# Gate weights loaded behind the first sample's loads, the columns of the other biases behind the first down projection, and the gate weight steps spread over three samples

## The chip, the cores and the metric

One Trainium2 chip, one core of it. The metric is the device time of one execution in microseconds (us); lower is better. The engines are TensorE (PE, matrix products), VectorE (DVE), ScalarE (ACT), GpSimd (POOL) and SyncE (SP, which here only issues DMAs). Each has its own queue of instructions and waits on semaphores. SBUF is the memory that the engines work in, PSUM the one that TensorE writes its products to.

## What is computed

There are 8 samples of 512 rows with 256 values. A sample picks one of eight profiles (down_w, down_b, up_w, up_b, ln_g, ln_b). The first stage is an adapter with a layer norm, the second a quantised gated feed-forward net whose weights are quantised in blocks of 32 values:

```python
z = jax.nn.relu(jnp.einsum('bsh,bhk->bsk', hidden, Wd) + bd)
y = hidden + jnp.einsum('bsk,bkh->bsh', z, Wu) + bu
mu = jnp.mean(y, axis=-1, keepdims=True)
var = jnp.mean(jnp.square(y - mu), axis=-1, keepdims=True)
c = (y - mu) * jax.lax.rsqrt(var + EPS) * g + b
...
x = act_qdq(x)
up = act_qdq(x @ lpbq_dequant(w_up).T)
gate = act_qdq(x @ lpbq_dequant(w_gate).T)
sig = fixed_qdq_u16(jax.nn.sigmoid(gate))
gate = act_qdq(gate * sig)
o = act_qdq(gate * up)
return o @ lpbq_dequant(w_down).T
```

Each `act_qdq` scales by the largest absolute value of the whole tensor, so each is a point at which all samples have to be there. `lpbq_dequant` divides each block of 32 weights by a scale, rounds, and multiplies by the scale.

## The kernel before

The change lies in the first stage, the adapter, which takes the first 57 us or so of the span. T is 8 (samples), H 256, K 128, P 128, Q 4 (groups of 128 rows of a sample). Everything is written out by hand: each engine has its own list of instructions in program order, and semaphores tie the lists together. No scheduler moves anything.

Per sample t the work of the stage goes round the engines:

- SP issues the loads: the profile's down weights (L370), up weights (L372), the rows x (L373), the bias row of the up projection, spread over all partitions (L374), and the turned x of the next sample (L376). The loads of the w_up and w_down weights stand behind those of samples 6 and 7 (L379). ScalarE's queue issues the turned x of sample 0 (L628) and the gate weights (L629, into `wnat[0]`, 768 KB) before anything else.
- TensorE makes the down projection (`project_down`, L1242), two matrix products of 512 columns, which the trace shows as four instructions.
- ScalarE adds the bias and takes the ReLU (`relu_z`, L599).
- TensorE makes the up projection (`project_up`, L1252), four products, eight instructions in the trace.
- VectorE adds x and the bias (L892). That sum of x and bias, `xb`, POOL has made before (`add_bias`, L448), from two buffers in turn.
- VectorE takes the statistics (L871, L874, L877, L878), POOL raises the variance to the power −1/2 (L470) and makes the shift (L473), and behind that POOL adds the bias for the sample two further on.
- ScalarE normalises (L624), TensorE transposes (L1263), ScalarE scales by g and adds b (L605), VectorE takes the largest absolute value (L809, from sample 3 on three samples late).

On ScalarE the ReLU of sample t+2 stands behind the normalising of sample t. ReLU, up projection and the add have two buffers each, so two samples are under way at a time.

Ahead of this, TensorE multiplies the identity by itself (`keep_clock`, L1231; `WARM[0]` is 10, and each such product is two instructions in the trace). Then it picks the samples' bias columns by small products of 8 rows by 8 columns (`columns`, L1278): first that of down_b, which the ReLU needs, then the four of ln_g and ln_b, for which it waits on `prow_in`. Behind the down projection of sample 0 stand two more products of the identity (`WARM_Z`).

VectorE quantises the gate weights ahead of its first add. `gate_weights(0)` takes the block scales (L809, L849, L850), `gate_weights(1)` divides and rounds to integers (L861), `gate_weights(2)` multiplies by the scales again (L864); the last two read two operands from SBUF. TensorE turns the result (L1309) behind the last sample's products. Of w_up and w_down POOL does the same in the next stage.

## Time and profile before

| | us |
|---|---|
| median of 3 runs | 338.02 (337.37 to 338.18) |
| the profiled execution | 338.12 |
| its span, first to last instruction | 336.3 |
| TensorE busy | 301.2 (90% of the span) |
| VectorE busy | 281.1 (84%) |
| ScalarE busy | 190.6 (57%) |
| POOL busy | 151.5 (45%) |

Times inside an execution count from the start of the span. The 1.8 us between the span and the execution's time lie around it. A row of the trace says when an instruction began, how long it took, its engine, its line, what it wrote and read, and how many it groups; in brackets how long the engine was idle before it and what ended that.

### The profile page before, as it was taken

Reading aid. Unit: us, or ns where it says so; the run is one execution under the profiler, and the core shown is the slowest. Engines: PE = TensorE matmul, PEld = TensorE weight load, DVE = VectorE, ACT = ScalarE, POOL = GpSimd, SP = SyncE. Lnnn points to the kernel's source line nnn. Section 1 sums busy time; section 2 is a strip of 40 time slices with the busy share of each in tenths; the row PEclk is TensorE's granted clock in tenths of the full one; section 3 lists DMA queues with packets and bytes.
Section 4 is the critical chain, followed back from the end, with each engine's and each line's share of the span. In section 5 each row is a group of like instructions: output and inputs, shape, how many; then the busy total and the mean of one; then the engine's idle time right before and its main releaser. Section 6 shows DMA issues by size and latency. Waiting matters only on the chain.

```text
span 336.3 us, 2916 instructions
## 1 busy us (share of the span) xinstructions
PE 301.2 (90%) x898; PEld 156.4 (47%) x898; DVE 281.1 (84%) x359; ACT 190.6 (57%) x199; POOL 151.5 (45%) x105
## 2 busy tenths in 40 slices
PE   7979998999999999999999999930079999999996
PEld 7646677444444445344444444410077444444443
DVE  1968998869689584988999989999999997999933
ACT  1049877132646455379999978899984720403100
POOL 0467763599999500033347009999785000000000
PEclk9999999999999999999999999995569999999999
DMA  7999800000000000004407100055753006133212
GB/s 257 340 379 384 300 1 3 0 0 0 0 2 0 0 1 0 0 2 187 187 16 311 47 0 0 1 204 213 265 194 125 0 24 228 43 129 108 82 43 95
DMA packets 14031, 35.06 MB, mean 104 GB/s; under 512 B 1321, under 2 KB 7233, under 8 KB 13249
## 3 DMA queue, kind: packets, MB, share of 16 engines
q1 hardware_dynamic: 13088, 33.58, 26.8%
q10 hardware_dynamic: 928, 1.31, 1.1%
q8 instruction: 6, 0.10, 0.1%
q14 instruction: 9, 0.07, 0.1%
HBM read 24.40 MB, written 10.49 MB: 104 GB/s over the span
## 4 chain that ended last, share of the span: by engine, by line
PE 68%; DVE 19%; issue 5%; ACT 4%; DMA 2%; POOL 1%; SPq 0%; DVEq 0%; ACTq 0%; POOLq 0%
PE ps L1343 28%; PE ps L1398 14%; PE ps L1469 9%; PE ps L1442 6%; PE ps L1242 4%; PE ps L1252 4%; DVE mx L809 3%; DVE gint L1099 2%; DVE wuT L1099 2%; ACT ps L763 2%; DVE gbuf L1170 2%; DMA gbuf<-in_L_cond_ln_b 2%; DVE gbuf L1147 2%; PE ps L1263 1%; DVE wuT L1133 1%
## 5 line engine op out<-in xcount | busy, mean ns | idle before, releaser
L1343 PE MATMUL ps<-ubuf,wuT 128*128 (+1 forms) x192 | 83.0, 593 | 0.0
L1343 PEld LDWEIGHTS ps<-ubuf,wuT 128*128 128x128 f32 x192 | 36.2, 190 | 45.2 <-issue 44.4
L1231 PE MATMUL ps<-ident 128*128 128x128 f32 x132 | 21.0, 325 | 24.8 <-DVE mx L1099 22.6
L809 DVE TENSOR_REDUCE mx<-ubuf 128x1 f32<-128x1024 f32 (+1 forms) x31 | 35.0, 1178 | 0.4 <-ACT ubuf L704 0.3
L809 DVE TENSOR_REDUCE mx<-gbuf 128x1 f32<-128x1536 f32 (+1 forms) x18 | 27.9, 1566 | 5.2 <-ACT gbuf L666 4.9
L1398 PE MATMUL ps<-ubuf,gbuf 128*128 128x512 f32 x72 | 32.0, 594 | 0.3 <-ACT gbuf L666 0.3
L1231 PEld LDWEIGHTS ps<-ident 128*128 128x128 f32 x132 | 19.8, 235 | 26.6 <-DVE mx L1099 23.0
L561 POOL TENSOR_SCALAR gbuf<-gbuf,sc 128x3072 int16<-128x3072 f32 (+1 forms) x9 | 22.9, 2544 | 17.8 <-DVE sc L829 17.0
L684 ACT ACTIVATE gbuf<-ps 128x512 f32<-128x512 f32 x36 | 21.5, 597 | 16.5 <-PE ps L1398 16.4
L704 ACT ACTIVATE ubuf<-ps 128x1024 f32<-128x1024 f32 x24 | 23.2, 1011 | 2.7 <-PE ps L1343 2.7
L1170 DVE SCALAR_TENSOR_TENSOR gbuf<-ps,sc,gbuf 128x512 f32<-128x512 f32 (+1 forms) x23 | 16.4, 723 | 9.5 <-PE ps L1469 9.5
L448 POOL TENSOR_TENSOR gbuf<-gbuf 128x1024 f32<-128x1024 f32 x8 | 18.9, 2365 | 11.3 <-DMA gbuf<-in_L_cond_up_b 11.3
L1398 PEld LDWEIGHTS ps<-ubuf,gbuf 128*128 128x128 f32 x72 | 13.5, 190 | 17.3 <-issue 15.8
L535 POOL TENSOR_SCALAR gint<-gbuf,sc 128x1536 int16<-128x1536 f32 (+1 forms) x3 | 5.9, 1976 | 34.8 <-DVE sc L829 29.1
L1343 PE MATMUL ps<-ubuf,gbuf 128*128 128x512 f32 x48 | 20.8, 594 | 0.7 <-DVE ubuf L933 0.7
L1442 PE MATMUL ps<-ubuf,wdT 128*128 128x512 f32 (+1 forms) x52 | 20.8, 561 | 0.4 <-ACT ubuf L776 0.4
L1398 PE MATMUL ps<-gbuf 128*128 128x512 f32 x48 | 20.9, 592 | 0.0
L1469 PE MATMUL ps<-gbuf 128*128 128x512 f32 (+1 forms) x48 | 19.0, 542 | 0.3 <-DVE gbuf L1170 0.3
L763 ACT ACTIVATE ps<-ubuf,sc 128x1536 int32<-128x1536 f32 x12 | 18.2, 1535 | 1.4 <-DVE mx L1099 1.0
L624 ACT ACTIVATE gbuf<-gbuf,ubuf 128x256 f32<-128x256 f32 x28 | 14.6, 590 | 7.7 <-POOL ubuf L473 7.7
L1252 PE MATMUL ps<-gbuf 128*128 128x256 f32 x64 | 16.1, 395 | 2.7 <-issue 1.6
L574 POOL TENSOR_SCALAR ubuf<-ubuf,sc 128x3072 int16<-128x3072 f32 (+1 forms) x7 | 17.2, 2462 | 2.6 <-ACT ps L763 2.4
(157 smaller groups left out, 580.8 us busy)
## 6 DMA issues: line engine op xcount, KB each, us to landing
up_spill<-ubuf SPq DMA_DIRECT2D x4, 1536.0 KB, 5.0
gbuf<-in_x SPq DMA_DIRECT2D x8, 512.0 KB, 8.2
ubuf<-in_x_turned SPq DMA_DIRECT2D x7, 512.0 KB, 8.8
ubuf<-up_spill SPq DMA_DIRECT2D x2, 1536.0 KB, 9.0
gbuf<-up_spill SPq DMA_DIRECT2D x4, 768.0 KB, 5.1
out<-gbuf SPq DMA_DIRECT2D x11, 256.0 KB, 2.0
gbuf<-in_x_turned SPq DMA_DIRECT2D x4, 512.0 KB, 4.1
gbuf<-in_x_turned SPq DMA_DIRECT2D x8, 256.0 KB, 3.4
```

What stands on the lines that cost most here:

```text
L561: pool.tensor_scalar(h16[:, 2 * TI * t + lo:2 * TI * t + hi], gtile(t)[:, lo:hi], col(K_H), -1.0, ALU.mult, ALU.mult)\
L684: act.activation(to[:, S * unit:S * (unit + 1)], ps[:, bank + unit, :], ACT.Copy).then_inc(gcopy_sb, 1)
L704: act.activation(ubuf[:, o:o + 2 * S], ps[:, 2 * q:2 * q + 2, :], ACT.Copy).then_inc(pair_sb, 1)
L763: act.activation(ua[n % 2].bitcast(I32), half_of(t, half), ACT.Abs, scale=col(K_U)).then_inc(uabs_ok, 1)
L809: return dve.tensor_reduce(o, i, axes, ALU.max, apply_absolute_value=True)
L1170: dve.scalar_tensor_tensor(to[:, lo:hi], ps[:, source, lo:hi], col(S_O), x[:, lo:hi], ALU.mult, ALU.add)\
L1231: pe.matmul(ps[:, bank, 0:P], ident[:, :], ident[:, :], start=k == 0, stop=k == n - 1)
L1252: ins = pe.matmul(ps[:, YB + 2 * (t % 2) + q // 2, H * (q % 2):H * (q % 2 + 1)], zT[t % 2][:, P * q:P * (q + 1)], wu[t], start=True, stop= ...
L1343: ins = pe.matmul(ps[:, j, :], wT[:, I * c + P * j:I * c + P * (j + 1)], ubuf[:, bass.ds(TE * position + S * c, S)], start=c == 0, stop=c ...
L1398: pe.matmul(ps[:, bank + unit, :], w, moving, start=fresh, stop=True, skip_group_check=not fresh).then_inc(gprod_ps, 1)
L1442: ins = pe.matmul(ps[:, 2 * s + c, a:b], wdT[:, H * j + P * c:H * j + P * (c + 1)], oq32[s][:, S * j + a:S * j + b], start=j == a == 0, st ...
L1469: ins = pe.matmul(ps[:, bank, lo:hi], weights[name](i), operand(p, name)[:, S * i + lo:S * i + hi], start=fresh and i == 0, stop=i == IC / ...
```

## The change

- The load of the gate weights leaves ScalarE's queue and goes to SP's, behind the four loads of sample 0 and ahead of the turned x of sample 1.
- `WARM[0]` is 5 in place of 10. Two products of the identity come behind the first column (`WARM_START`), the two behind the first down projection are gone (`WARM_Z`).
- The columns of ln_g and ln_b, with their wait, stand between the down and the up projection of sample 0.
- VectorE does only the block scales ahead of its first add. The division comes behind the statistics of sample 0; the multiplication is cut in two halves, behind the statistics of samples 1 and 2.

```diff
--- before.py
+++ after.py
@@ -51,8 +51,8 @@
     TOP_SIGMOID_AT, TOP_AT = 4, 3
 
 
-    WARM_Z = 2
-    WARM = (10, 4, 8, 5, 7)
+    WARM_START = 2
+    WARM = (5, 4, 8, 5, 7)
     WARM_PACED = ((2 * T - 5, 8), (2 * T - 3, 8), (2 * T - 2, 7), (2 * T - 1, 7))
 
     STAT_PARTS = [(t, t, 0, Q) for t in range(T - 1)] + [(T - 1, T - 1, 0, Q // 2), (T - 1, T, Q // 2, Q)]
@@ -372,6 +372,8 @@
                 sp.dma_start(wu[t], up_w[bass.ds(r, 1), :, :].rearrange("a k h -> k (a h)")).then_inc(wu_in[t], 16)
                 sp.dma_start(xs[t], x_t[t]).then_inc(x_in[t], 16)
                 sp.dma_start(bu[t], up_b[bass.ds(r, 1), :].to_broadcast([P, H])).then_inc(bu_in[t], 16)
+                if t == 0:
+                    sp.dma_start(*weight_rows(0, w_gate)).then_inc(wnat_in[0], 16)
                 if t + 1 < T:
                     sp.dma_start(xT[t + 1], x_turned[t + 1]).then_inc(xT_in[t + 1], 16)
                 for m, after, w in ((1, T - 2, w_up), (2, T - 1, w_down)):
@@ -626,7 +628,6 @@
                 ins.then_inc(yn_ok, 1)
 
             act.dma_start(xT[0], x_turned[0]).then_inc(xT_in[0], 16)
-            act.dma_start(*weight_rows(0, w_gate)).then_inc(wnat_in[0], 16)
             act.wait_ge(const_ok, 4)
             act.activation(topi[:, :], half_neg[:, 0:1], ACT.Sigmoid).then_inc(table_ok, 1)
             act.wait_ge(pcol_ps, 1)
@@ -854,6 +855,7 @@
             def gate_weights(step):
                 wide, whole, fine = (v.rearrange("p (n b) -> p n b", b=BLOCK) for v in (wnat[0], gint[:, 0, :], wdeq[0]))
                 ws, winv = (wscale[:, 0, k, :].rearrange("p (n a) -> p n a", a=1).to_broadcast([P, NB, BLOCK]) for k in (0, 1))
+                mid = NB // 2
                 if step == 0:
                     weight_scales(0)
                 if step == 1:
@@ -861,7 +863,10 @@
                     dve.tensor_tensor(whole, wide, winv, ALU.mult).then_inc(wwhole_ok, 1)
                 if step == 2:
                     dve.wait_ge(wwhole_ok, 1)
-                    dve.tensor_tensor(fine, whole, ws, ALU.mult).then_inc(wdeq_ok, 1)
+                    dve.tensor_tensor(fine[:, 0:mid], whole[:, 0:mid], ws[:, 0:mid], ALU.mult).then_inc(wwhole_ok, 1)
+                if step == 3:
+                    dve.wait_ge(wwhole_ok, 2)
+                    dve.tensor_tensor(fine[:, mid:NB], whole[:, mid:NB], ws[:, mid:NB], ALU.mult).then_inc(wdeq_ok, 1)
 
 
             def statistics(n):
@@ -881,8 +886,7 @@
                 dve.wait_ge(c_sb, HC * (t + 1))
                 reduce_abs(mx[:, t:t + 1], ubuf[:, TE * t:TE * (t + 1)]).then_inc(cmax_ok, 1)
 
-            for step in range(3):
-                gate_weights(step)
+            gate_weights(0)
             for t in range(T - 1):
                 s = t % 2
                 dve.wait_ge(y_ps, t + 1)
@@ -892,6 +896,8 @@
                 dve.tensor_tensor(ys[s], ps[:, YB + 2 * s:YB + 2 * s + 2, :].rearrange("p a n -> p (a n)"), xb[s], ALU.add).then_inc(y_sb, 1)
                 dve.wait_ge(y_sb, t + 1)
                 statistics(t)
+                if t < 3:
+                    gate_weights(t + 1)
                 if 3 <= t < T - 2:
                     take_cmax(t - 3)
                 if t == T - 3:
@@ -1282,10 +1288,10 @@
             pe.wait_ge(brow_in, 16)
             pe.wait_ge(hot_ok, 1)
             columns(0, 1, 7)
+            keep_clock(WARM_START)
+            project_down(0)
             pe.wait_ge(prow_in, 32)
             columns(1, NPC, 6)
-            project_down(0)
-            keep_clock(WARM_Z, bank=5)
             project_up(0)
             for t in range(1, T):
                 project_down(t)
```

SP's queue before, from its first DMA to the first load of sample 1:

```order
L363 DMA ids<-in_itok_B_6 8x8
L364 DMA gbuf<-in_L_cond_down_b 8x128
L365 DMA gbuf<-in_L_cond_ln_g 8x256
L366 DMA gbuf<-in_L_cond_ln_b 8x256
...
L370 DMA gbuf<-in_L_cond_down_w 128x2x128
L372 DMA gbuf<-in_L_cond_up_w 128x256
L373 DMA gbuf<-in_x 128x1024
...
L374 DMA gbuf<-in_L_cond_up_b 128x256
L376 DMA ubuf<-in_x_turned 128x1024
```

And now:

```order
L370 DMA gbuf<-in_L_cond_down_w 128x2x128
L372 DMA gbuf<-in_L_cond_up_w 128x256
L373 DMA gbuf<-in_x 128x1024
...
L374 DMA gbuf<-in_L_cond_up_b 128x256
L376 DMA ubuf<-in_L_ffn_w_gate 128x6x256
L378 DMA ubuf<-in_x_turned 128x1024
```

The gate weights now stand in one queue with the samples' loads, ahead of all those of sample 1.

TensorE before, from the warm-up to the down projection of sample 1 (`ident` is the identity, `hot` picks the profile):

```order
L1231 MATMUL ps<-ident 128x128 x10
L1278 MATMUL ps<-hot,gbuf 128x8 x5
L1242 MATMUL ps<-ubuf,gbuf 128x512 x2
L1231 MATMUL ps<-ident 128x128 x2
L1252 MATMUL ps<-gbuf 128x256 x4
L1242 MATMUL ps<-ubuf,gbuf 128x512 x2
```

And now:

```order
L1237 MATMUL ps<-ident 128x128 x5
L1284 MATMUL ps<-hot,gbuf 128x8
L1237 MATMUL ps<-ident 128x128 x2
L1248 MATMUL ps<-ubuf,gbuf 128x512 x2
L1284 MATMUL ps<-hot,gbuf 128x8 x4
L1258 MATMUL ps<-gbuf 128x256 x4
L1248 MATMUL ps<-ubuf,gbuf 128x512 x2
```

Four of the five column products moved from ahead of the first down projection to behind it.

VectorE before, from the gate weights' block scales to the end of sample 0's statistics:

```order
L809 TENSOR_REDUCE gbuf<-ubuf 128x48
L849 TENSOR_SCALAR gbuf<-gbuf 128x48
L850 RECIPROCAL gbuf<-gbuf 128x48
L861 TENSOR_TENSOR gint<-ubuf,gbuf 128x1536
L864 TENSOR_TENSOR ubuf<-gint,gbuf 128x1536
L892 TENSOR_TENSOR gbuf<-ps,gbuf 128x1024
L871 BN_STATS gbuf<-gbuf 128x6 x4
...
L878 TENSOR_SCALAR ubuf<-ubuf 128x4
```

And now, to the second step behind the statistics of sample 1 (L896 is the add):

```order
L810 TENSOR_REDUCE gbuf<-ubuf 128x48
L850 TENSOR_SCALAR gbuf<-gbuf 128x48
L851 RECIPROCAL gbuf<-gbuf 128x48
L896 TENSOR_TENSOR gbuf<-ps,gbuf 128x1024
L876 BN_STATS gbuf<-gbuf 128x6 x4
...
L883 TENSOR_SCALAR ubuf<-ubuf 128x4
L863 TENSOR_TENSOR gint<-ubuf,gbuf 128x1536
L896 TENSOR_TENSOR gbuf<-ps,gbuf 128x1024
...
L883 TENSOR_SCALAR ubuf<-ubuf 128x4
L866 TENSOR_TENSOR ubuf<-gint,gbuf 128x768
```

The two steps with two SBUF operands moved from ahead of the first add to behind the statistics.

## Rows read from the trace of the kernel before

**Rows 1.** Chain that ended last: start us, us, what held it, number of instructions.

```profile
1.87 5.10 DMA gbuf<-in_L_cond_ln_b
7.01 1.87 PE ps L1278 x8
8.88 3.71 PE ps L1242 x4
13.53 2.35 PE ps L1252 x8
15.88 1.73 PE ps L1242 x4
...
32.70 1.97 PE ps L1252 x8
...
37.30 1.98 PE ps L1252 x8
```

**Rows 2.** Timeline, 0 to 16 us: start, us, engine, line, what.

```profile
1.65 4.63 PE L1231 MATMUL ps<-ident 128*128 128x128 f32 x20 [1.65 <-POOL prof_i L440]
...
7.12 1.75 DVE L809 TENSOR_REDUCE gbuf<-ubuf 128x48 f32<-128x1536 f32 x1 [4.46 <-DMA ubuf<-in_L_ffn_w_gate]
...
9.61 1.76 DVE L861 TENSOR_TENSOR gint<-ubuf,gbuf 128x1536 int16<-128x1536 f32 x1
...
12.70 0.69 ACT L599 ACTIVATE gbuf<-ps,ubuf 128x512 f32<-128x512 f32 x1 [5.68 <-PE ps L1242]
...
15.92 1.22 DVE L892 TENSOR_TENSOR gbuf<-ps,gbuf 128x1024 f32<-128x1024 f32 x1 [0.66 <-PE ps L1252]
```

**Rows 3.** Timeline and DMA issues (last number: us to landing), first loads.

```profile
0.73 0.39 ACTq L628 DMA_DIRECT2D ubuf<-in_x_turned  x1
ubuf<-in_x_turned ACTq DMA_DIRECT2D x1, 512.0 KB, 3.3
3.23 0.43 SPq L370 DMA_DIRECT2D gbuf<-in_L_cond_down_w  x1
gbuf<-in_L_cond_down_w SPq DMA_DIRECT2D x1, 128.0 KB, 4.1
15.21 2.36 POOL L448 TENSOR_TENSOR gbuf<-gbuf 128x1024 f32<-128x1024 f32 x1 [1.57 <-DMA gbuf<-in_L_cond_up_b]
```

**Rows 4.** DMA, ScalarE's queue at 4.2 to 5.8 us; all at 10.3 to 13.

```profile
q10 hardware_dynamic: 544, 0.55, 99.3%
...
DMA packets 606, 1.01 MB, mean 373 GB/s; under 512 B 57, under 2 KB 431, under 8 KB 606
```

**Rows 5.** Timeline, sample 0 behind its statistics, to sample 2's add.

```profile
19.21 1.03 POOL L470 TENSOR_TENSOR ubuf<-ubuf 128x4 f32<-128x4 f32 x1 [1.64 <-DVE ubuf L878]
...
20.57 2.08 ACT L624 ACTIVATE gbuf<-gbuf,ubuf 128x256 f32<-128x256 f32 x4 [2.18 <-POOL ubuf L473]
...
25.32 1.23 DVE L892 TENSOR_TENSOR gbuf<-ps,gbuf 128x1024 f32<-128x1024 f32 x1 [1.57 <-PE ps L1252]
```

**Rows 6.** Timeline, and line 462 (min/median/max ns): VectorE and POOL side by side.

```profile
11.30 2.35 POOL L448 TENSOR_TENSOR gbuf<-gbuf 128x1024 f32<-128x1024 f32 x1 [9.70 <-DMA gbuf<-in_L_cond_up_b]
11.41 3.85 DVE L864 TENSOR_TENSOR ubuf<-gint,gbuf 128x1536 f32<-128x1536 int16 x1
...
97.57 2.52 DVE L975 CUSTOM_DVE_ANT_0 gbuf<-ubuf,gbuf 128x1536 f32<-128x1536 f32 x1
...
L462 POOL TENSOR_SCALAR ubuf<-ubuf x2: 1473/2162/2851, 80.1 to 98.6; 128x1536 f32<-128x1536 f32 x2
...
175.33 2.75 POOL L544 TENSOR_SCALAR ubuf<-gbuf 128x3072 uint16<-128x3072 f32 x1
...
177.25 0.83 DVE L1056 SCALAR_TENSOR_TENSOR mx<-top,topi 128x1 f32<-128x1 int32 x1
```

**Rows 7.** Timeline, what VectorE and POOL start behind sample 3's statistics.

```profile
33.04 1.21 DVE L809 TENSOR_REDUCE mx<-ubuf 128x1 f32<-128x1024 f32 x1
...
33.21 1.02 POOL L470 TENSOR_TENSOR ubuf<-ubuf 128x4 f32<-128x4 f32 x1 [0.98 <-DVE ubuf L878]
```

## The prediction

> **What bounds the kernel now.** I read the chain that ended last, from its start. One row shows a load of ln_b, [rows 1]; the engine after it is TensorE: eight matrix instructions for the columns of the other biases from 7.01 us, the down projection of sample 0 from 8.88, its up projection from 13.53. VectorE's add for sample 0 starts at 15.92 [rows 2]. So the first sample waits for ln_b and for columns that it doesn't need. The gate weights are ahead of it too: VectorE reduces them from 7.12 us [rows 2], but its work was done before TensorE's was, as the chain says.
>
> From sample 1 on the chain is again mostly TensorE, but what sets the pace is a ring of engines. For sample 0 [rows 2, 3]: add at 15.92, the power on POOL at 19.21, the normalising on ScalarE at 20.57, and behind that, on ScalarE, the ReLU of sample 2, whose up projection lets the add of sample 2 start at 25.32. Two such rings run side by side, even and odd samples, each 9.40 us a round: 4.65 from add to normalising, 4.75 from there to the add two samples on. A microsecond won at the first add reaches the end only if the ring keeps it. And late in the stage TensorE has little room: the up projections of samples 4 and 5 start at 32.70 and 37.30 [rows 1], 4.60 apart, the same as an up and a down projection and a set of transposes. So the add of sample 5 can't be nearer to that of sample 4 than 4.6 us, and the later of the two rings decides the end.
>
> **The start of sample 0.** Removed: 10 of 20 warm-up instructions, at 4.63 us for 20 [rows 2], so the warm-up ends near 3.9. Then come the first column (0.4 to 0.6 us) and two warm-up matmuls, 4 instructions at 0.22, so TensorE is free for the down projection near 5.3. It also needs its weights. Their load is issued at 3.23 us and took 4.1 us, to 7.33 [rows 4]. Low bound: the 512 KB of x_turned, issued at 0.73, landed in 3.3 us; less 384 KB at 373 GB/s [rows 5] that is 2.25 us for 128 KB, so 5.5. High bound: 7.33 as now. I take 5.5, because in the stretch from 4.2 to 5.8 us the queue that carries the gate weights had 99.3% of the DMA engines' time [rows 5], and that load is now behind the bias row of sample 0.
>
> The Trainium skill, "DMA: Bandwidth & Descriptors", section "Queues, rings and completion order", says that each DMA engine takes turns between the queues that have work. By that alone the sample's weights would have got half of the engines beside the gate weights, and the move would free little: the sum would then go by 7.33. The trace doesn't look like turns there.
>
> From 5.5: down projection 3.6 (8.88 to 12.6, at the slow level of the clock: 3.71 for the four instructions that take 1.73 later), the eight columns 1.8 (7.01 to 8.8), then the up projection [rows 1]. The columns are put where the ReLU, 0.69 us [rows 2], was waited for; they cost 1.1 more than it hides, but 1.8 no longer stand in front. The up projection begins near 10.9. It took 2.35 with its first instructions slow, 1.97 when all are at the fast level, and would take up to twice 1.97 when all are slow; TensorE rose from the 1.2 to the 2.4 GHz level after it had multiplied without a gap from 8.88 to about 14, and now the small columns stand in such a run. So the first add starts between 12.8 and 14.8; I take 13.5, which is **2.4 us earlier**. Bounds of the gain: 3.1 and 1.1; with weights at 7.33 it is 0.5 or nothing.
>
> VectorE must be there too: the scales of the gate weights stand ahead of the first add in its queue and now wait for a later load. The load has 1664 KB from the sample's first weights to its own end; from 4.7 us at 285 (below) to 373 GB/s that is 9.3 to 10.7, and the scales take 2.5 (7.12 to 9.61 [rows 2]): 11.8 to 13.2. Covered by TensorE, with 0.3 to spare at the late end.
>
> **The bias of sample 1.** POOL adds it when its row has landed: at 15.21 now, for 2.36 us [rows 4]. The bytes ahead of it are the same 3072 KB after x_turned of sample 0. Now they take from 4.03 to 15.07, 11.0 us or 285 GB/s. They would start 0.7 later (4.7, since the queue is empty until the sample's loads come): 15.7 at the same rate, 13.4 at 373 GB/s. I take 14.6; POOL is then at it from 14.7 to 17.1.
>
> **The gate weight steps.** Taken off from ahead of the first add: 1.76 us [rows 2] and 3.85 [rows 6]. They were covered by TensorE, so this alone gives nothing now, but would be late next: left where they are, they'd hold the first add until 17 or so. Put behind the statistics of samples 0, 1 and 2. The second step's 3.85 holds a wait: POOL's bias add began 0.11 us before it and ended at 13.65 [rows 6], which leaves 1.6 us of work until 15.26. So each half alone takes about 0.95, with its start.
>
> What counts is whom they hold. VectorE starts what follows the statistics before POOL's power starts: 33.04 against 33.21 [rows 7]. A step there has two SBUF operands, and such an instruction and POOL's exclude each other in both directions: the step above waited for POOL; POOL's line 462, of 1.47 us, took 2.85 behind VectorE's line 975 [rows 6]; and VectorE's one-element product at 177.25 took 0.83 us, until POOL's conversion was over [rows 6]. So the power of samples 0, 1 and 2 waits for the step, and normalising waits for the power.
>
> The Trainium skill, "SBUF — State Buffer", section "Who interferes with whom", has this as an exclusive lock that the second to issue waits for in full. By it the sum is the one below; without it, that of the first rival. No row of this trace has POOL's four-element power beside such an instruction, so that it is held is an inference.
>
> Sum for the even ring: statistics of sample 0 end at 13.5 + 3.2 = 16.7, but POOL has the port until 17.1. Step 1 runs 17.1 to 18.9. The power ends some 0.9 later (1.03 alone, its first part overlaps: line 462 ended 1.3 behind its blocker where it takes 1.47), 19.8; normalising starts at 20.1 against 20.57, **−0.5**. The add of sample 2 is then 0.5 early. Its step, 0.95, puts its power back by 0.95 + 0.9 − 1.1 = 0.75: sample 4's add is **0.25 late**. Odd ring: the add of sample 1 waits for step 1, 18.9 (−1.6); its step waits for POOL's bias add of sample 2, 20.1 to 22.5, and its power comes after both, 24.2; normalising is 0.6 to 0.7 early. The later ring decides, by TensorE's 4.6. Total **+0.3 us**. Nothing later in the program moves; the gate weights are turned only behind the last sample's products, so their later finish is covered.
>
> Against the profiled execution, 338.12 us with a span of 336.3, that is 338.4; against the median, 338.02, it is **338.3**. About 0.3%, 1.0 us, can be told from no change.
>
> **Range of this case.** Bias row at 15.7 instead of 14.6: +1.35. At 13.4, with the first add at 12.8: step 1 starts at 16.0, −0.8. First add at 14.8: +1.2. So 337.2 to 339.4.
>
> **Rivals.** *The power isn't held*, since it touches four elements. Then normalising of sample 0 starts at 18.6 or so, the add of sample 2 at 23.4 to 23.6 (VectorE is free from 18.9 + 3.2 + 1.0), and the whole even ring is 1.8 early; the odd one: add 1.6 early, held 0.2 by POOL, 1.4 early. Total −1.4: **336.6**. For it: the size of the operation; against it: the waits in [rows 6].
>
> *The first loads stay late*: the sample's weights land at 7.3 whatever stands in the queue. First add at 7.33 + 3.6 + 1.8 + 2.0 to 3.9 = 14.7 to 16.6, statistics end at 17.9 to 19.8; against 17.1 that is +0.8 to +2.7 on top of +0.3; middle **339.9**. It decides from a first add of 14.6 on. For it: the DMA rule above; against it: the 99.3%. The same side has the case that the slow clock lasts through the up projection and the down projection of sample 1, +1.2.
>
> *The change does only its first part*, neither POOL nor VectorE late: the 2.4 us of the first add reach the end, 335.6. Against it: the adds of samples 1 and 2 stand behind steps that had cover before.
>
> **How the numbers follow.** Forecast +0.3 with its own range: 0.62. Power not held: 0.18. Late loads or clock: 0.15. All of the first gain: 0.05. The forecast's range crosses the lower limit hardly and the upper one at its end (0.03), and the smallest late load stays within 1.0. Faster by over 0.3%: 0.22; within: 0.62; slower: 0.16. The range from 336.4 to 339.6 takes in the first rival and half of the second.
>
> **What the profile after would show.** Down projection of sample 0 near 5.5 and VectorE's first add near 13.5; scales done by then. POOL's power of sample 0 drawn out from 1.03 to about 2.6 us behind step 1, those of samples 1 and 2 to 1.8 or started late; normalising of sample 0 near 20.1; the up projections of samples 4 and 5 near 32.95 and 37.55, a quarter late. If the power keeps 1.03 us beside a step, the first rival has it. If the down projection starts at 7 or later, the second. The forecast would be wrong altogether if the loads of sample 2 or 3 became what POOL waits for.

## The result, and the profile after

| | before | after |
|---|---|---|
| median, us | 337.75 (337.37 to 338.18, 4 runs) | 341.08 (340.66 to 341.68, 4 runs) |
| the profiled execution, us | 338.12 | 341.68 |
| its span, us | 336.3 | 339.9 |

The ratio is 1.0087, with a 95% interval of 1.0063 to 1.0112. The kernel became 3.3 us slower; 338.3 had been forecast, with a range of 336.4 to 339.6. The time lies outside of the range.

One slip first: three groups of rows carry other numbers in the prediction than over the rows. What the prediction calls [rows 3] is the group headed Rows 5, its [rows 4] is Rows 3, and its [rows 5] is Rows 4. From here on a number is the one over the rows.

The timeline of the changed kernel, 5 to 39 us, as in Rows 2, 3, 5 and 6: start, us, engine, line, what.

```profile
5.62 3.01 PE L1248 MATMUL ps<-ubuf,gbuf 128*128 128x512 f32 x4
...
9.55 1.97 PE L1258 MATMUL ps<-gbuf 128*128 128x256 f32 x8
...
10.66 2.34 POOL L450 TENSOR_TENSOR gbuf<-gbuf 128x1024 f32<-128x1024 f32 x1 [9.06 <-DMA gbuf<-in_L_cond_up_b]
...
12.65 1.75 DVE L810 TENSOR_REDUCE gbuf<-ubuf 128x48 f32<-128x1536 f32 x1 [10.10 <-DMA ubuf<-in_L_ffn_w_gate]
...
14.42 3.54 PE L1248 MATMUL ps<-ubuf,gbuf 128*128 128x512 f32 x4 [2.90 <-DMA gbuf<-in_L_cond_down_w]
...
15.03 1.16 DVE L896 TENSOR_TENSOR gbuf<-ps,gbuf 128x1024 f32<-128x1024 f32 x1
...
17.15 2.34 POOL L450 TENSOR_TENSOR gbuf<-gbuf 128x1024 f32<-128x1024 f32 x1 [4.15 <-DMA gbuf<-in_L_cond_up_b]
...
17.95 1.58 DVE L882 TENSOR_SCALAR ubuf<-ubuf 128x4 f32<-128x4 f32 x1
...
19.51 1.75 DVE L863 TENSOR_TENSOR gint<-ubuf,gbuf 128x1536 int16<-128x1536 f32 x1
19.67 2.47 POOL L472 TENSOR_TENSOR ubuf<-ubuf 128x4 f32<-128x4 f32 x1 [0.18 <-DVE ubuf L883]
...
22.46 2.08 ACT L626 ACTIVATE gbuf<-gbuf,ubuf 128x256 f32<-128x256 f32 x4 [3.71 <-POOL ubuf L475]
...
24.74 0.95 DVE L866 TENSOR_TENSOR ubuf<-gint,gbuf 128x768 f32<-128x768 int16 x1
24.90 1.66 POOL L472 TENSOR_TENSOR ubuf<-ubuf 128x4 f32<-128x4 f32 x1 [0.18 <-DVE ubuf L883]
...
25.20 3.49 PE L1258 MATMUL ps<-gbuf 128*128 128x256 f32 x8 [2.63 <-issue]
...
28.73 1.23 DVE L896 TENSOR_TENSOR gbuf<-ps,gbuf 128x1024 f32<-128x1024 f32 x1 [3.05 <-PE ps L1258]
```

Read it from the top. TensorE starts the down projection of sample 0 at 5.62 and is done with the up projection at 11.5: the new start works. But VectorE idles for 10.10 us until the gate weights have landed, at 12.65. Its scales stand ahead of the first add, which starts at 15.03 (15.92 before). The loads of sample 1 stand behind the gate weights, so TensorE waits 2.90 us for the down weights and POOL gets the bias row at 17.15 (15.21 before). POOL's bias add then overlaps the end of the statistics of sample 0: VectorE's operation on four elements (L882), at 17.95, takes 1.58 us. Step 1 starts at 19.51, with POOL's power of sample 0 behind it, at 2.47 us in place of 1.03. Normalising starts at 22.46 (20.57 before), and TensorE's up projection for sample 2, after 2.63 us without work, takes 3.49 us in place of 1.97. The add of sample 2 is at 28.73, against 25.32: 3.4 us late. The first rounding of the next stage starts at 62.68 against 58.73, which is 3.95; the rest of the program gives back 0.35 of it (span +3.6).

The same in windows of the changed kernel: stretch, its length, busy time of PE, weight loads, VectorE, ScalarE and POOL, the granted clock, the DMA share, GB/s.

```profile
5.00:7.50 2.50, 2.50 (x7) 1.47 (x7) 0.00 (x0) 0.00 (x0) 0.00 (x0) 1.00 0.88 297
7.50:10.00 2.50, 2.50 (x13) 1.62 (x12) 0.00 (x0) 0.89 (x2) 0.00 (x0) 1.00 0.73 209
10.00:12.50 2.50, 1.53 (x8) 1.00 (x6) 0.00 (x0) 0.00 (x0) 1.84 (x1) 1.00 1.04 383
12.50:15.00 2.50, 0.58 (x1) 0.30 (x2) 2.28 (x3) 0.00 (x0) 0.50 (x1) 0.93 1.04 334
15.00:17.50 2.50, 2.50 (x4) 0.67 (x2) 2.46 (x6) 0.00 (x0) 0.35 (x1) 0.50 1.00 355
...
22.50:25.00 2.50, 0.08 (x1) 0.00 (x0) 2.47 (x11) 2.50 (x5) 2.32 (x2) 0.98 1.07 381
25.00:27.50 2.50, 2.29 (x6) 1.88 (x7) 0.68 (x1) 0.73 (x3) 2.42 (x3) 0.50 1.04 388
```

And of the kernel before:

```profile
5.00:7.50 2.50, 2.29 (x12) 1.97 (x10) 0.38 (x1) 0.18 (x1) 0.00 (x0) 1.00 1.09 378
7.50:10.00 2.50, 2.50 (x9) 1.96 (x10) 2.40 (x4) 0.00 (x0) 0.00 (x0) 1.00 0.63 218
...
15.00:17.50 2.50, 2.50 (x9) 1.19 (x7) 1.81 (x3) 0.00 (x0) 2.29 (x1) 1.00 1.03 382
```

The granted clock is 0.50, the 1.2 GHz level, from 15 to 17.5 us and again from 25 to 27.5, each time right behind a stretch in which TensorE had nothing to do (0.58 us busy of 2.5 ahead of the first, 0.08 ahead of the second). Before, it was 1.00 from 15 to 17.5. The Trainium skill, "TensorE: Matmul & The Clock Gate", Part 1, describes the lower level as the state that TensorE falls back to and that activity releases; these two windows agree. At the start the granted clock doesn't show the level: it reads 1.00 in all windows up to 12.5 us, while the down projection of sample 0 takes 3.01 us and the same instructions take 1.88 at 20.70. There the level is read from durations alone. The DMA rate from 5 to 7.5 is 297 GB/s in place of 378.

DMA issues of the changed kernel, from two windows (last number: us to landing); the first answers to the 4.1 in Rows 3:

```profile
gbuf<-in_L_cond_down_w SPq DMA_DIRECT2D x1, 128.0 KB, 2.2
```

```profile
ubuf<-in_L_ffn_w_gate SPq DMA_DIRECT2D x1, 768.0 KB, 7.4
gbuf<-in_L_cond_up_b SPq DMA_DIRECT2D x1, 128.0 KB, 5.7
```

### The profile page after: what moved, and what is told of

Read it like the earlier page. It is cut to its first block, busy times and chain, and to the rows that moved or that the text cites. A ratio compares the mean times of both kernels' runs of the same rounds, so it can differ in the third digit from the quotient of the medians.

```text
span 339.9 us, 2897 instructions
## 1 busy us (share of the span) xinstructions
PE 300.4 (88%) x888; PEld 154.5 (45%) x888; DVE 280.5 (83%) x360; ACT 190.7 (56%) x199; POOL 154.0 (45%) x105
## 4 chain that ended last, share of the span: by engine, by line
PE 66%; DVE 19%; issue 6%; ACT 4%; DMA 2%; SPq 2%; POOL 1%; DVEq 0%; ACTq 0%; POOLq 0%
PE ps L1349 27%; PE ps L1404 14%; PE ps L1475 8%; PE ps L1448 6%; PE ps L1258 3%; DVE mx L810 3%; PE ps L1248 3%; DVE gint L1105 2%; DVE wuT L1105 2%; DMA gbuf<-in_L_cond_down_w 2%; ACT ps L764 2%; DVE gbuf L1176 2%; DVE gbuf L1153 2%; PE ps L1269 1%; DVE wuT L1139 1%
## 5 line engine op out<-in xcount | busy, mean ns | idle before, releaser
L1237 PE MATMUL ps<-ident 128*128 128x128 f32 x122 | 19.1, 318 | 24.8 <-DVE mx L1105 22.6
L1404 PE MATMUL ps<-ubuf,gbuf 128*128 128x512 f32 x72 | 32.0, 594 | 0.3 <-ACT gbuf L667 0.3
L1237 PEld LDWEIGHTS ps<-ident 128*128 128x128 f32 x122 | 17.4, 226 | 25.7 <-DVE mx L1105 23.2
L450 POOL TENSOR_TENSOR gbuf<-gbuf 128x1024 f32<-128x1024 f32 x8 | 18.9, 2356 | 13.2 <-DMA gbuf<-in_L_cond_up_b 13.2
L1258 PE MATMUL ps<-gbuf 128*128 128x256 f32 x64 | 17.3, 417 | 4.8 <-issue 3.9
L1349 PE MATMUL ps<-ubuf,gbuf 128*128 128x512 f32 x48 | 20.8, 594 | 0.7 <-DVE ubuf L939 0.7
L1248 PE MATMUL ps<-ubuf,gbuf 128*128 128x512 f32 x32 | 17.8, 687 | 2.9 <-DMA gbuf<-in_L_cond_down_w 2.9
L764 ACT ACTIVATE ps<-ubuf,sc 128x1536 int32<-128x1536 f32 x12 | 18.2, 1535 | 1.4 <-DVE mx L1105 1.0
```

What stands on the lines that cost most here:

```text
L764: act.activation(ua[n % 2].bitcast(I32), half_of(t, half), ACT.Abs, scale=col(K_U)).then_inc(uabs_ok, 1)
L1237: pe.matmul(ps[:, bank, 0:P], ident[:, :], ident[:, :], start=k == 0, stop=k == n - 1)
L1248: ins = pe.matmul(ps[:, ZB + t % 2, :], wd[t][:, K * c:K * (c + 1)], xT[t][:, S * c:S * (c + 1)], start=c == 0, stop=c == HC - 1)
L1258: ins = pe.matmul(ps[:, YB + 2 * (t % 2) + q // 2, H * (q % 2):H * (q % 2 + 1)], zT[t % 2][:, P * q:P * (q + 1)], wu[t], start=True, stop= ...
L1349: ins = pe.matmul(ps[:, j, :], wT[:, I * c + P * j:I * c + P * (j + 1)], ubuf[:, bass.ds(TE * position + S * c, S)], start=c == 0, stop=c ...
L1404: pe.matmul(ps[:, bank + unit, :], w, moving, start=fresh, stop=True, skip_group_check=not fresh).then_inc(gprod_ps, 1)
```

## The experiments

There were three suspects: where the gate weights' **load** stands, the **hold** between VectorE's steps and POOL, and TensorE's **clock**. Every ratio is to the kernel before, run beside it. Beside these experiments its medians are 338.2 to 338.9 us, with single runs from 336.7 to 340.8; beside the changed kernel it was 337.75, and the changed kernel was not run again. So a share of the 0.87% below is good to about 0.3%. Fill products are products of the identity whose results nothing reads.

### One part of the change at a time

**e1: the changed kernel with the load back in its old place.**

```diff
-                if t == 0:
-                    sp.dma_start(*weight_rows(0, w_gate)).then_inc(wnat_in[0], 16)
...
+            act.dma_start(*weight_rows(0, w_gate)).then_inc(wnat_in[0], 16)
```

> The changed kernel with the gate weight load back at the head of ScalarE's queue. Theory 'loads' (the 3.3 us come mostly from the 768 KB standing in one queue ahead of sample 1's loads): the weights of sample 1 land near 12.9 us and not 14.4, POOL's bias add for sample 1 starts near 15.2 and not 17.15, TensorE has no gap of 2.9 us and stays fast; the add of sample 0 starts near 13.3 because the sample's own weights land at 7.3 again. What is left is the holding of POOL's power behind the steps: about +0.7 us, 338.5. Theory 'steps alone' (the whole loss is the steps between the samples): no gain from the load's place, 340 to 341.

Measured: 339.39 us, 1.0016 [0.9984, 1.0048], so the place of the load costs about 0.7% of the 0.87%. The ten runs lie between 337.7 and 341.5, and the profiled one, of 341.4, is among the slowest, so its trace doesn't show the gain. The loads come as expected: the reduction of the gate weights is at 6.69 and sample 1's bias add at 14.76. But the down projection of sample 0 waits for its weights until 7.26 and takes 3.75 us, so that the first add is at 16.36 and not near 13.3; the power of sample 0 takes 2.47 again.

**e2: of the change only TensorE's part** (`WARM`, `WARM_START`, the columns moved).

```diff
-    WARM_Z = 2
-    WARM = (10, 4, 8, 5, 7)
+    WARM_START = 2
+    WARM = (5, 4, 8, 5, 7)
...
+            keep_clock(WARM_START)
+            project_down(0)
...
-            project_down(0)
-            keep_clock(WARM_Z, bank=5)
```

> The kernel before with only TensorE's part of the change (shorter warm-up, columns of the other biases behind the first down projection). Both theories: the first add is then held by VectorE's gate weight steps, which end at 15.26 us, so it starts 0.6 us earlier at most; total 0 to -0.6 us, 337.3 to 337.8. If the clock suffers from the columns in the run (a third theory), TensorE is slow for sample 0 and 1 and the time is 338.5 or more.

Measured: 338.60 us, 0.9981 [0.9953, 1.0008]: no loss, and no gain that can be told. The down projection of sample 0 starts at 7.11 and is slow (3.75 us; with the whole warm-up, in e11, it takes 1.88); the first add is at 16.39. The 338.5 or more expected for a loss by the clock is met in microseconds, but not beside the kernel before, which ran at 338.9 here.

**e3: of the change only the load**, in SP's queue as in the changed kernel.

> The kernel before with only the gate weight load moved to SP's queue behind sample 0's loads; the steps stay ahead of the first add. The load lands near 12.6 us as in the changed kernel, the steps end between 18.5 and 21 us, so the first add is 3 to 5 us late and all of it reaches the end: 341 to 342.5. If the load's place were harmless, about 338 to 339.

Measured: 345.52 us, 1.0180 [1.0130, 1.0231]. It is the worst of all, because both large steps still stand ahead of the first add. VectorE and POOL in its timeline:

```profile
15.42 1.76 DVE L862 TENSOR_TENSOR gint<-ubuf,gbuf 128x1536 int16<-128x1536 f32 x1
...
16.80 2.58 POOL L450 TENSOR_TENSOR gbuf<-gbuf 128x1024 f32<-128x1024 f32 x1 [3.63 <-DMA gbuf<-in_L_cond_up_b]
17.21 3.79 DVE L865 TENSOR_TENSOR ubuf<-gint,gbuf 128x1536 f32<-128x1536 int16 x1
20.92 1.21 DVE L893 TENSOR_TENSOR gbuf<-ps,gbuf 128x1024 f32<-128x1024 f32 x1
```

The first add is at 20.92, 5 us late. The time is worse than the 342.5 expected, and the clock has a part in it: TensorE then waits 6.97 us for sample 2's ReLU, and its up projection takes 3.75 us. So the load's new place needs the spread steps: with them the whole change costs 0.87%, without them this part costs 1.8%.

**e4: of the change only the spread steps.**

```diff
-            for step in range(3):
-                gate_weights(step)
+            gate_weights(0)
...
+                if t < 3:
+                    gate_weights(t + 1)
```

> The kernel before with only the gate weight steps spread over samples 0 to 2. Theory 'port' (POOL's power can't read SBUF while a step with two SBUF operands runs): the first add stays at 15.9 us, the powers of samples 0, 1 and 2 take about 2.5, 1.7 and 1.7 us, and the even samples come out 1.45 + 0.65 us late: about +2.1 us, 339.9. If holding the power doesn't reach the end: within 0.5 us of the kernel before.

Measured: 340.94 us, 1.0045 [1.0017, 1.0073]. The first add comes at 13.15, 2.8 us earlier than before (15.9 had been expected), and the kernel is slower all the same. The early add isn't the steps' doing alone. TensorE's instructions up to there are those of the kernel before, and in this execution they are early and fast: the down projection of sample 0 starts at 7.39 and takes 1.98 us, against 8.81 and 3.78 in the timeline of the kernel before. The powers take 2.47, 1.66 and 1.66 us; TensorE then waits 3.80 us, and the up projection of sample 2 runs from 22.87 at the low level:

```profile
7.39 1.98 PE L1247 MATMUL ps<-ubuf,gbuf 128*128 128x512 f32 x4
...
22.87 3.49 PE L1257 MATMUL ps<-gbuf 128*128 128x256 f32 x8 [3.80 <-issue]
```

### The hold between VectorE and POOL

**e5: the changed kernel with the block scales in PSUM**, so that steps 1 and 2 read only one operand from SBUF.

```diff
+                    dve.tensor_copy(ps[:, 7, 128:128 + NB], wscale[:, m, 0, :])
+                    dve.reciprocal(ps[:, 7, 64:64 + NB], wscale[:, m, 0, :]).then_inc(wscale_ok, 1)
...
+                winv, wp = (ps[:, 7, o:o + NB].rearrange("p (n a) -> p n a", a=1).to_broadcast([P, NB, BLOCK]) for o in (64, 128))
...
-                    dve.tensor_tensor(fine[:, 0:mid], whole[:, 0:mid], ws[:, 0:mid], ALU.mult).then_inc(wwhole_ok, 1)
+                    dve.tensor_tensor(fine[:, 0:mid], whole[:, 0:mid], wp[:, 0:mid], ALU.mult).then_inc(wwhole_ok, 1)
```

The edit also adds two waits: VectorE's for the copy of the first column, ahead of writing the scales, and TensorE's for step 2, ahead of the first transposes.

> The changed kernel with the block scales of the gate weights written to PSUM, so that steps 1 and 2 (behind samples 0 and 1) have only one operand in SBUF; step 3 keeps two. Theory 'port': POOL's power takes 1.03 us again behind samples 0 and 1, not 2.47 and 1.66, and still 1.66 behind sample 2; normalising of samples 0 and 1 is 1.4 and 0.6 us earlier. With the shorter gap before the up projection of sample 2 the clock may hold too. Total 338 to 339.5. If the held power is not what costs, 341 as the changed kernel.

Measured: 339.58 us, 1.0027 [1.0001, 1.0054], so about 0.6% comes back. Step 1 and the power of sample 0 in its timeline, beside each other:

```profile
19.07 1.74 DVE L869 TENSOR_TENSOR gint<-ubuf,ps 128x1536 int16<-128x1536 f32 x1
19.24 1.03 POOL L472 TENSOR_TENSOR ubuf<-ubuf 128x4 f32<-128x4 f32 x1 [0.18 <-DVE ubuf L889]
```

The step takes what it took, but the power goes beside it in 1.03 us. The power of sample 2, whose step still reads two operands from SBUF, takes 1.66. So the hold is shown, and what ends it: an operand in PSUM. This is what the Trainium skill, "SBUF — State Buffer", section "Who interferes with whom", says of a VectorE instruction with two inputs in SBUF against one with a single input there.

**e7: the changed kernel with the gate weights' load behind sample 1's bias row, and the scales, the division and the first half of the multiplication one sample later each** (the scales behind the statistics of sample 0); the second half stays behind sample 2.

```diff
-                if t == 0:
+                if t == 1:
                     sp.dma_start(*weight_rows(0, w_gate)).then_inc(wnat_in[0], 16)
...
-            gate_weights(0)
...
-                    gate_weights(t + 1)
+                    gate_weights(t)
+                if t == 2:
+                    gate_weights(3)
```

> The changed kernel with the gate weight load one sample further back in SP's queue (behind the bias row of sample 1), the block scales behind the statistics of sample 0, the division behind those of sample 1, the whole multiplication behind those of sample 2. Theory 'loads': the first add isn't held by the gate weights and starts near 11.6 us, the down projection of sample 1 finds its loads and starts by 12.5, POOL's bias add for sample 1 starts by 13.5. Total 337 to 338.5. If only the number of steps between samples counts, 340 to 341.

Measured: 339.10 us, 1.0028 [1.0007, 1.0049], a gain of 0.6% but above the 338.5 expected. Now the first add is at 12.94 and sample 1's bias add at 14.70: with the load out of the way, both are where the prediction had wanted them (13.5 and 14.7) or earlier. The timeline also has the power once behind a reduction, with one SBUF operand, and once behind the division:

```profile
17.06 1.74 DVE L810 TENSOR_REDUCE gbuf<-ubuf 128x48 f32<-128x1536 f32 x1
17.23 1.03 POOL L472 TENSOR_TENSOR ubuf<-ubuf 128x4 f32<-128x4 f32 x1 [0.17 <-DVE ubuf L883]
...
23.04 1.75 DVE L863 TENSOR_TENSOR gint<-ubuf,gbuf 128x1536 int16<-128x1536 f32 x1
23.20 2.46 POOL L472 TENSOR_TENSOR ubuf<-ubuf 128x4 f32<-128x4 f32 x1 [0.18 <-DVE ubuf L883]
```

Two VectorE instructions of the same length, and the same power behind each: 1.03 against 2.46. The loads of sample 2 are what is late instead: its down projection starts at 18.63 after 1.56 us of waiting for the turned x, and its bias add waits until 20.67.

**e8: e7 with the division's scales in PSUM and 2 and 3 fill products** ahead of the up projections of samples 1 and 2.

> As e7_load_after_1, with the division's scales in PSUM (POOL's power of sample 1 not held) and 2 and 3 products of the identity ahead of the up projections of samples 1 and 2. By the theories loads, port and clock together the best of the lot: 336.5 to 337.5, faster than the kernel before.

Measured: 337.85 us, 0.9992 [0.9964, 1.0020]: level with the kernel before, and not below it as expected. The powers take 1.03, 1.02 and 1.66 us, the adds of samples 0 to 2 are at 13.06, 19.25 and 24.45, and TensorE's up projection of sample 2 at 21.45 takes 1.97. But the down projection of sample 1, which no fill precedes, is slow behind a wait of 1.94 us, at a granted clock of 0.50 from 12.5 to 15 us:

```profile
12.38 3.64 PE L1256 MATMUL ps<-ubuf,gbuf 128*128 128x512 f32 x4 [1.94 <-DMA gbuf<-in_L_cond_down_w]
```

### Where the load stands

**e9: the changed kernel with the gate weights ahead of sample 0's bias row in SP's queue.**

```diff
-                sp.dma_start(bu[t], up_b[bass.ds(r, 1), :].to_broadcast([P, H])).then_inc(bu_in[t], 16)
                 if t == 0:
                     sp.dma_start(*weight_rows(0, w_gate)).then_inc(wnat_in[0], 16)
+                sp.dma_start(bu[t], up_b[bass.ds(r, 1), :].to_broadcast([P, H])).then_inc(bu_in[t], 16)
```

> The changed kernel with the gate weight load one place further ahead in SP's queue, before the bias row of sample 0. Open is why the DMA engines move only 120 to 230 GB/s from 7.5 to 10 us in the changed kernel. Theory 'bias row' (the row that is spread over all partitions is what goes slowly): the slow stretch moves behind the gate weights, these land near 10 us instead of 12.6, the first add starts near 13 instead of 15.0 us; total 340 or less. Theory 'start of the queue' (the slow stretch comes whatever stands there): the gate weights land at 12 or later, total 341.

Measured: 340.24 us, 1.0060 [1.0035, 1.0086]. Its windows, for comparison with those of the changed kernel:

```profile
5.00:7.50 2.50, 2.50 (x6) 1.37 (x6) 0.00 (x0) 0.00 (x0) 0.00 (x0) 1.00 0.88 296
7.50:10.00 2.50, 2.50 (x6) 0.93 (x4) 0.00 (x0) 0.41 (x1) 0.00 (x0) 1.00 0.96 315
10.00:12.50 2.50, 2.50 (x10) 2.29 (x10) 1.91 (x2) 0.47 (x2) 0.18 (x1) 1.00 0.78 242
```

The slow stretch of the DMA engines moves with the bias row: 315 GB/s from 7.5 to 10 us in place of 209, and 242 in place of 383 in the stretch after that. The gate weights land 2.1 us earlier (the reduction is at 10.56). What that wins at the scales is lost again: POOL's bias add of sample 0 starts at 12.32 and holds VectorE's second scale operation, on 48 elements, which takes 2.36 us in place of 0.19:

```profile
12.35 2.36 DVE L850 TENSOR_SCALAR gbuf<-gbuf 128x48 f32<-128x48 f32 x1
```

TensorE ends its up projection of sample 0 just as late, at 15.0, since it runs slow from the start in this execution (3.75 us for the down projection, 3.78 for the up projection), and the first add is at 15.11, as without the swap. So the slow stretch goes with the bias row of sample 0. Why isn't shown. That the row is spread over 128 partitions can't be all: the rows of the later samples are spread in the same way, and from 17.5 us on the rate of the changed kernel stays at 378 to 405 GB/s, up to 32.5 us, in windows of 2.5.

**e10: the changed kernel with the gate weights in ScalarE's queue, behind its wait for the product of the first column**, so that they are issued as late as on SP but in a queue of their own.

> The changed kernel with the gate weight load issued on ScalarE's queue once the first column product is done, about 4.3 us. The sample's own weights then have the engines first, and the two queues share them. Theory 'one queue is slow': the engines are filled from both queues, the slow stretch is shorter, gate weights land near 9.5, sample 1's weights near 13 us; first add near 12.5; total 339 to 340, about as e1_load_back or a little better. If the bytes alone count: as the changed kernel, 341.

Measured: 341.81 us, 1.0090 [1.0058, 1.0121], no better than SP's queue. The two queues share the engines, 167 GB/s from 7.5 to 10 us, and the load takes 9.6 us instead of 7.4:

```profile
14.50 1.75 DVE L809 TENSOR_REDUCE gbuf<-ubuf 128x48 f32<-128x1536 f32 x1 [11.94 <-DMA ubuf<-in_L_ffn_w_gate]
```

So a queue of its own doesn't help a load that is issued beside the first sample's: the gate weights are 1.85 us later than in SP's queue, and sample 1's bias add, at 16.84, is 0.3 us earlier.

### TensorE's clock

**e6: e1 with 3 and 9 fill products** ahead of the up projections of samples 1 and 2.

```diff
+    FILL = {1: 3, 2: 9}
...
+                if t in FILL:
+                    if t == 1:
+                        pe.wait_ge(pcol_sb, 2)
+                    keep_clock(FILL[t])
                 project_up(t)
```

> The changed kernel with the load back on ScalarE's queue (as e1_load_back) plus products of the identity between down and up projection of samples 1 and 2 (3 and 9 of them), results unused, so that TensorE has no gap while it waits for the ReLU. Theory 'clock': the up projection of sample 2 takes 1.97 us and not 2.8 to 3.5, its add comes 4.75 us after the normalising of sample 0 in every run: 1 to 1.5 us less than e1_load_back where that was slow, about 338 and with less spread. If the clock is no part of the loss, 339.4 as e1_load_back.

Measured: 339.21 us, 1.0020 [0.9990, 1.0050], the same as e1. The up projection of sample 2 takes 1.97 us, from 23.57, but the time does not follow. This one tells little: e1's runs lie 3.8 us apart, and e6's 3. The profiled execution took 340.08 us with a span of 336.7, so 1.6 us more than usual of it lie outside of the program's first and last instruction; some runs of the kernel before have this too.

**e12: the changed kernel with fill products**: 11 ahead of the down projection of sample 1, 3 and 9 as in e6.

> The changed kernel with products of the identity, results unused, in TensorE's three gaps: 11 ahead of the down projection of sample 1, 3 and 9 ahead of the up projections of samples 1 and 2. Theory 'clock': the down projection of sample 1 takes 1.9 instead of 3.5 us and the up projection of sample 2 1.97 instead of 3.49; total 1.5 to 2 us less than the changed kernel, 339 to 339.5. If the clock is no part of the loss: 341.

Measured: 339.80 us, 1.0046 [1.0021, 1.0071], about 0.4% better than the changed kernel. The two projections that ran slow, in its timeline:

```profile
14.69 1.95 PE L1249 MATMUL ps<-ubuf,gbuf 128*128 128x512 f32 x4 [0.71 <-DMA gbuf<-in_L_cond_down_w]
...
24.79 1.96 PE L1259 MATMUL ps<-gbuf 128*128 128x256 f32 x8 [1.53 <-issue]
```

1.95 in place of 3.54, and 1.96 in place of 3.49. The first add (15.25) and the powers (2.47, 1.66, 1.66) stay as they were, and the add of sample 2 comes at 26.80, 1.9 us earlier: 1.5 by its projection and 0.4 because the bias add of sample 1 started at 16.73 in this execution. So the clock is a cause of its own, though the intervals of e12 and of the changed kernel touch.

**e11: e2 with all ten warm-up products** (`WARM = (10, ...)`).

> The kernel before with only the columns of the other biases moved behind the first down projection; the warm-up stays at 10 products, 2 more come behind the first column, so that TensorE is busy until the sample's weights land (7.3 us). The gate weights and their steps stay as before. By the theories together (no step behind the samples, no load ahead of sample 1, no gap at the start) the only version with no new wait: first add 1.5 to 2.5 us earlier, total -1 to -1.5 us, 336.8 to 337.3 beside 338.3. If VectorE's second step waits for POOL's bias add (3.85 us as before), the first add can't be earlier than 15.3: -0.5 us.

Measured: 339.24 us, 1.0010 [0.9981, 1.0039], runs from 337.1 to 341.0: no gain, where 0.5 to 1.5 us had been expected. Its timeline:

```profile
10.72 2.55 POOL L448 TENSOR_TENSOR gbuf<-gbuf 128x1024 f32<-128x1024 f32 x1 [9.12 <-DMA gbuf<-in_L_cond_up_b]
11.10 3.79 DVE L864 TENSOR_TENSOR ubuf<-gint,gbuf 128x1536 f32<-128x1536 int16 x1
...
17.93 1.22 DVE L892 TENSOR_TENSOR gbuf<-ps,gbuf 128x1024 f32<-128x1024 f32 x1
...
22.19 3.75 PE L1252 MATMUL ps<-gbuf 128*128 128x256 f32 x8 [3.14 <-issue]
...
25.98 1.23 DVE L892 TENSOR_TENSOR gbuf<-ps,gbuf 128x1024 f32<-128x1024 f32 x1 [4.18 <-PE ps L1252]
```

With the warm-up whole, the down projection of sample 0 takes 1.88 us, from 7.65, against 3.75 in e2. The add of sample 1 is 2.6 us earlier than before (17.93 against 20.53), and that of sample 2 is 0.7 later (25.98 against 25.32). Being early makes TensorE wait 3.14 us, the clock falls, and 1.8 us are lost at once.

### All together

**e13: e11 with 3 and 12 fill products** ahead of the up projections of samples 1 and 2.

> The kernel before with the columns of samples 1 to 3 moved to where the changed kernel computes them and the warming products of e11, plus identity products (3 and 12) on TensorE ahead of the up projections of samples 1 and 2, whose results nothing reads. The gate weights keep their place and their two steps. Theory (the early start of e11 is lost because TensorE waits about 2 us before the up projection of sample 2 and then runs it at the lower clock level, 3.7 us in place of 1.97): with the fill that projection takes 1.97 us again, the add of sample 2 ends by 24.3 and the kernel is 1 to 1.5 us faster than before, 337.0 to 337.5. Rival (the ring's own chain decides, or the later part of the program absorbs the gain): same as e11, 338 to 339.

Measured: 337.11 us (336.6 to 337.6), **0.9958 [0.9938, 0.9978]**. The projection and the add of sample 2:

```profile
22.47 1.97 PE L1253 MATMUL ps<-gbuf 128*128 128x256 f32 x8 [0.35 <-issue]
...
24.48 1.23 DVE L893 TENSOR_TENSOR gbuf<-ps,gbuf 128x1024 f32<-128x1024 f32 x1 [2.38 <-PE ps L1253]
```

The projection is back at 1.97 and the add 1.5 us earlier than in e11. It starts at 24.48 and ends at 25.71, where the expectation had its end by 24.3; the time is in the theory's range all the same, and the spread of the runs shrinks from 3.9 us to 1.0. In this execution VectorE's step 2 began just ahead of POOL's bias add (11.02 against 11.14), took 1.76 us, and it was POOL that was held, so the first add came at 15.08 behind POOL: whichever of the two is second waits.

**e14: e13 with the gate weights' scales in PSUM** for both steps, as in e5.

> The kernel of e13 with the scales of the gate weights written to PSUM in both steps, so that neither step waits for GpSimd's bias add. Theory (a VectorE operation whose operands are all in SBUF waits while GpSimd reads and writes SBUF): step 2, 3.79 us in e11, falls to about 1.8, the first add ends at 12.7 in place of 14.8, and the kernel is 1.5 to 2.3 us faster than before, about 336.3. Rival (with everything of sample 0 early, sample 1 waits for its bias row and nothing is gained over e13): 337.0 to 338.

Measured: 336.15 us (335.7 to 336.6), **0.9924 [0.9899, 0.9949]**. Step 2, behind the same bias add of POOL (10.70), and the first add:

```profile
11.05 1.75 DVE L871 TENSOR_TENSOR ubuf<-gint,ps 128x1536 f32<-128x1536 int16 x1
...
13.15 1.23 DVE L899 TENSOR_TENSOR gbuf<-ps,gbuf 128x1024 f32<-128x1024 f32 x1 [0.34 <-POOL gbuf L449]
```

3.79 us in e11, where POOL began first too (10.72 against 11.10), has become 1.75. The first add is at 13.15 to 14.38, and not over by 12.7 as expected: POOL's bias add, done at 13.05, is what ends last now. This version beats both kernels, and e13 by 1.0 us in the medians.

**e15: the changed kernel with all three causes taken away**: e1, e5 and the fill of e6.

> The changed kernel with all three suspected causes taken away at once: the load of the gate weights back at the head of ScalarE's queue, the scales of steps 1 and 2 in PSUM, and 3 and 9 identity products ahead of the up projections of samples 1 and 2. The steps stay spread over three samples and the columns stay moved. Theory (these three make up the whole loss of 3.3 us): the power of samples 0 to 2 takes 1.03 us, the up projection of sample 2 takes 1.97, and the kernel is 0.3 to 1 us faster than before, 337.3 to 338. Rival (something else that the change does costs too): still 339 or more.

Measured: 337.58 us, 0.9993 [0.9963, 1.0024]. The loss is gone: the three causes make it up, within the 0.3% to either side that the interval leaves. The power of sample 2, expected at 1.03 us, took 1.66, because step 3 still reads two operands from SBUF. The runs fall into two groups, seven from 336.8 to 338.0 and five from 339.5 to 341.0, and why is open; the profiled one, of 336.83, shows only the first.

**e16: the kernel before with only the fill of e13.**

> The kernel before with nothing changed but the identity products of e13 (3 and 12, results unused) ahead of the up projections of samples 1 and 2. Theory (e13's gain is the earlier start from the moved columns, which the fill only protects): the fill alone gives at most 0.3%, 337.9 to 338.8, and the adds of samples 0 to 2 stay near 15.9, 20.5 and 25.3. Rival (e13's gain is the fill's, since some executions of the kernel before lose time to the clock too): 337.1 to 337.5, as e13.

Measured: 337.32 us (336.8 to 339.4), 0.9986 [0.9961, 1.0011]. In ratio the fill alone gives 0.14%, as the theory has it; in microseconds it comes out below the theory's 337.9, and its adds (14.80, 18.56, 24.68) lie up to 2 us earlier than in the profile before. Here ln_b had landed by 6.58 and its columns took 1.05 us, against 7.01 and 1.87 in Rows 1. TensorE was done with the up projection of sample 0 at 13.9, and the first add waited for VectorE's step 2 (3.79 us, until 14.8). The intervals of e13 and e16 overlap, so how e13's 0.42% divides between columns and fill isn't settled.

**e17: the changed kernel with the fill of e12 and the scales of e5**, so that only the load's place is left.

> The changed kernel with the fill of e12 (11 identity products ahead of the down projection of sample 1, 3 and 9 ahead of the up projections of samples 1 and 2) and the scales in PSUM of e5 together: of the three suspected causes only the place of the load is left. Theory: the power of samples 0 and 1 is not held and up(2) takes 1.97 us, but the first add stays at 15.0 or later behind the gate weights' scales and the bias row of sample 1 at 17; 338.3 to 339.2, that is 0.7 to 1.6 us above e15. Rival (the load's place costs nothing once clock and port are dealt with): 337.5 to 337.9, as e15.

Measured: 338.57 us, 1.0016 [0.9989, 1.0043]. The powers of samples 0 and 1 take 1.03 and 1.02 us, the up projection of sample 2 takes 1.97, the first add is at 15.58 and the bias add of sample 1 at 16.97. By the medians that is 1.0 us above e15, inside the 0.7 to 1.6 expected; the ratios differ by 0.23% with intervals that overlap.

## Why the prediction was wrong

**TensorE's new start: the place right, the speed a matter of the execution.** The down projection was forecast at 5.5 and is at 5.62. The sample's weights took 2.2 us to land in place of 4.1. e1 and e2, with the gate weights in the old queue, start that projection at 7.26 and 7.11. The up projection, forecast near 10.9, is at 9.55 and takes 1.97 us, since the down projection took 3.01 and not 3.6 and the columns 1.05 and not 1.8. That is luck of the profiled execution: the same down projection, started at 5.62 to 5.81, took 1.92 us in e8, 2.59 in e7, 3.67 in e5 and 3.75 in e9, and in the last two the up projection ran from 11.03 and 11.22 at 3.38 and 3.78 us. The kernel before varies in the same way. Its down projection of sample 0 starts at 8.81 and takes 3.78 us; in e3, e4 and e16, whose TensorE program is the same up to there, it starts at 7.74, 7.39 and 7.56 and takes 1.98, 1.98 and 3.45. So "they were covered by TensorE", of the two steps, holds for the one execution that the prediction read: in e16 step 2 ended last.

**The gate weights' landing: wrong, and the first step that failed.** "9.3 to 10.7 ... Covered by TensorE, with 0.3 to spare at the late end" became 12.65 for the start of the reduction, so the scales ended at 15.1 and not by 13.2, and the first add, taken at 13.5, came at 15.03, behind VectorE and not TensorE. That alone would have put step 1 at about 18.2 (15.03 and the 3.2 of add and statistics); the next term made it 19.51. The rates of 285 to 373 GB/s were taken for a stretch that had 218 in its middle even before, and 297 and then 209 now; 1664 KB in the 7.9 us from 4.7 to 12.6 are 216 GB/s. The slow stretch goes with sample 0's bias row (e9), which the changed order puts in front of the gate weights; what makes it slow is open.

**The bias of sample 1: mis-sized by the same rate.** Forecast at 14.6 within 13.4 to 15.7, measured at 17.15; 3072 KB from 4.7 us on are 253 GB/s. (At the prediction's 373 GB/s they would have landed at 13.1, not 13.4; that changes nothing in its range, as sample 0's statistics end later than that bias add.) POOL is busy until 19.49 and not 17.1, and step 1 moves from 17.1 to 19.51: **+2.4 us**. The term in the sum was the right one; its size was not. A part had been overlooked as well: VectorE's operation on four elements at 17.95, the last part of the statistics but one and no step, is held by POOL too.

**The held power: right.** From step 1 to normalising the forecast has 3.0 us (17.1 to 20.1), the trace 2.95 (19.51 to 22.46). The powers take 2.47, 1.66 and 1.66; 2.6 and 1.8 had been forecast. e5 and e7 show the cause. The rival that the power isn't held falls.

**The clock: missing from the central sum.** From normalising of sample 0 to the add of sample 2 the forecast kept 4.75 us as before; it was 6.27. The difference, **+1.5 us**, is the up projection of sample 2 at the 1.2 GHz level. The prediction looked at the clock only where TensorE starts, and its "+1.2" was for the up projection of sample 0 and the down projection of sample 1. That down projection did run slow, but under the cover of VectorE's wait. e12 takes the slow projections away and gains 0.4%.

With these two terms the forecast's add of sample 2, 0.5 us before 25.32, becomes 24.8 + 2.4 + 1.5 = 28.7, and the trace has 28.73. By the end of the stage the forecast's +0.3 with the same two terms is +4.2, against 3.95 measured; the up projections of samples 4 and 5, forecast near 32.95 and 37.55, are at 36.74 and 41.25.

**The rivals.** That first loads stay late (339.9) came nearest in time but not in mechanism: they came early, and those of sample 1 late. The last sentence of the prediction named this kind of failure, for samples 2 and 3; it was sample 1, and it should have been a rival with a price.

**Not additive.** Taking away one cause gives back 0.7% (e1), 0.6% (e5) or 0.4% (e12), in sum 1.7% of a loss of 0.87%. In microseconds against the changed kernel it is 1.7, 1.5 and 1.3, in sum 4.5 of 3.3. Likely each of the three makes room in which another has less to hold up; e5 has a case of it, where without the hold TensorE waits 2.08 us in place of 2.63 ahead of the up projection of sample 2. So none of them is the share of the loss that its experiment alone would show.
